# Expert eviction split over ScalarE and VectorE, and the next chunk's LayerNorm spread over other experts

## The edit

One part alters the order of the next chunk's LayerNorm: tile 2 is issued in expert 1, between the transposes of tiles 0 and 1, and tile 3 in expert 2, ahead of the transposes of tile 2. The other part splits the eviction: ScalarE scales both halves from PSUM into one of two buffers tmpev, and VectorE adds the 1024 columns to acc. A bank counts as free after the addition.

```diff
-                    for mt_ in ({0: (0, 1), 2: (2, 3)}.get(e_, ())):
-                        ln1_tap[mt_] = emit_ln1_tile(ch + 1, mt_)
-                    for mt_ in ({1: (0, 1), 2: (2,), 3: (3,)}.get(e_, ())):
-                        pre_ln[ch + 1] = emit_ln1_tr(mt_, ln1_tap[mt_])
+                    sched = {0: (("t", 0), ("t", 1)),
+                             1: (("r", 0), ("t", 2), ("r", 1)),
+                             2: (("t", 3), ("r", 2)),
+                             3: (("r", 3),)}
+                    for kind, mt_ in sched.get(e_, ()):
+                        if kind == "t":
+                            ln1_tap[mt_] = emit_ln1_tile(ch + 1, mt_)
+                        else:
+                            pre_ln[ch + 1] = emit_ln1_tr(mt_, ln1_tap[mt_])
...
+                last_tad = {0: None, 1: None}
                 for m in ((3, 2, 0, 1) if e_ == NE - 1 else (2, 3, 0, 1)):
-                    w0 = [tmm8, tw_m[m], racc_tok[m]]
+                    par = m % 2
+                    tsc_w = [tmm8, tw_m[m], last_tad[par]]
                     if prev_ev[m] is not None:
-                        w0.append(prev_ev[m])
-                    ta0 = p.op("vector", lambda e, m=m, e_=e_:
-                               e.scalar_tensor_tensor(acc[:, m, 0:512], pb[m * 2][:, 0:512],
-                                                      wsb[:, m * 4 + e_:m * 4 + e_ + 1],
-                                                      acc[:, m, 0:512], ALU.mult, ALU.add),
-                               waits=w0, inc="V")
-                    ta1 = p.op("vector", lambda e, m=m, e_=e_:
-                               e.scalar_tensor_tensor(acc[:, m, 512:1024], pb[m * 2 + 1][:, 0:512],
-                                                      wsb[:, m * 4 + e_:m * 4 + e_ + 1],
-                                                      acc[:, m, 512:1024], ALU.mult, ALU.add),
-                               inc="V")
-                    scale_prev[m] = ta1
-                    prev_ev[m] = ta1
-                    bank_free[m * 2] = ta0
-                    bank_free[m * 2 + 1] = ta1
+                        tsc_w.append(prev_ev[m])
+                    p.op("scalar", lambda e, m=m, e_=e_, par=par:
+                         e.activation(tmpev[:, par, 0:512], pb[m * 2][:, 0:512], AF.Copy,
+                                      scale=wsb[:, m * 4 + e_:m * 4 + e_ + 1]),
+                         waits=tsc_w)
+                    tsc1 = p.op("scalar", lambda e, m=m, e_=e_, par=par:
+                                e.activation(tmpev[:, par, 512:1024], pb[m * 2 + 1][:, 0:512], AF.Copy,
+                                             scale=wsb[:, m * 4 + e_:m * 4 + e_ + 1]),
+                                inc="Sc")
+                    scale_prev[m] = tsc1
+                    tad = p.op("vector", lambda e, m=m, par=par:
+                               e.tensor_add(acc[:, m, :], acc[:, m, :], tmpev[:, par, :]),
+                               waits=[tsc1, racc_tok[m]], inc="V")
+                    prev_ev[m] = tad
+                    last_tad[par] = tad
+                    bank_free[m * 2] = tad
+                    bank_free[m * 2 + 1] = tad
```

## What the kernel has to compute

```python
x = x + attn(layernorm(x))     # K, u, gates = xn @ Wk, xn @ Wugg; scan over time; @ Wout; inner residual
# experts, on x = layernorm(x):
router_probs = softmax(x @ Wr + br)
top_k_probs, top_k_idx = top_k(router_probs, 2);  top_k_probs /= sum(top_k_probs)
h = gelu(einsum('bsd,edf->bsef', x, W1) + b1)         # 1024 -> 4096, 4 experts
expert_out = einsum('bsef,efd->bsed', h, W2) + b2     # 4096 -> 1024
out = sum(expert_out[top_k_idx] * top_k_probs)
```

## Where the time went without the edit

| | us |
|---|---|
| median of 2 runs | 7042.6 |
| the two runs | 7005.58 and 7079.62 |
| the profiled execution, its own time | 6998.9 |
| span of its slowest core | 6997.4 |
| TensorE matmuls busy | 4952.9 (71%) |
| VectorE busy | 1516.6 (22%) |
| ScalarE busy | 1282.1 (18%) |
| mean granted clock, core 0 | 0.878 |

### Its profile

The page is one execution under the profiler, slowest core; times in us unless marked ns, Lnnn a source line. Parts: engine busy times, 40 slices in busy tenths (PEclk is TensorE's granted clock), DMA queues, the critical chain, the costliest instruction groups (busy, mean ns, idle before and its releaser), DMA issues.

```text
span 6997.4 us, 64304 instructions; the slowest of 8 cores (6957.3 to 6997.4 us)
## 1 busy us (share of the span) xinstructions
PE 4952.9 (71%) x22689; PEld 2221.1 (32%) x23137; DVE 1516.6 (22%) x3636; ACT 1282.1 (18%) x2134; POOL 297.5 (4%) x489
## 2 busy tenths in 40 slices
PE   0011111169887988798879887988888988898898
PEld 0000000024333433343334333434333433343344
DVE  2112222231123112411141115110421042104200
ACT  1000000021212121221122112221222122212121
POOL 0000000000000000000000000000000000000000
PEclk9965555579998999899989998999899998998899
DMA  4666666634341434144424342434233433334243
GB/s 127 168 204 225 223 223 228 228 104 156 127 169 67 151 132 167 70 144 132 144 96 146 127 150 97 142 125 167 97 127 128 148 128 107 135 123 154 97 148 129
DMA packets 337827, 1006.76 MB, mean 144 GB/s; under 512 B 87524, under 2 KB 120420, under 8 KB 276072
## 3 DMA queue, kind: packets, MB, share of 16 engines
q0 software_dynamic: 92736, 473.99, 19.8%
q1 hardware_dynamic: 123816, 440.54, 18.5%
q10 hardware_dynamic: 120960, 88.10, 3.9%
HBM read 897.69 MB, written 104.86 MB: 143 GB/s over the span
## 4 chain that ended last, share of the span: by engine, by line
PE 63%; DMA 15%; DVE 12%; issue 4%; ACT 4%; ACTq 1%; DVEq 1%; POOL 0%; SPq 0%; POOLq 0%
PE pb L831 25%; PE pb L791 25%; PE pb L534 10%; DMA sW<-h_sb 10%; PE pb L642 3%; DMA sWA<-h_sb 3%; DVE h_sb L296 2%; DMA slab<-sW 1%; DVE hneg L568 1%; DMA h_sb<-sWA 1%; DVEq L86 1%; ACTq L304 1%; DMA sWout<-h_sb 1%; DVE h_sb L293 1%; DVE stv L660 1%
## 5 line engine op out<-in xcount | busy, mean ns | idle before, releaser
L831 PE MATMUL pb<-slab,h_sb 128*128 128x512 bf16 x8025 | 1801.6, 385 | 128.1 <-ACT xnf L450 81.1
L791 PE MATMUL pb<-xnf2h,slab 128*128 128x512 bf16 x8023 | 1781.1, 381 | 52.5 <-DVE acc L843 25.9
L534 PE MATMUL pb<-xnf,slab 128*128 128x512 bf16 x3134 | 728.3, 391 | 1092.2 <-DMA slab<-sWA 1040.3
L831 PEld LDWEIGHTS pb<-slab,h_sb 128*128 128x128 bf16 x8192 | 808.1, 99 | 1118.9 <-issue 182.9
L791 PEld LDWEIGHTS pb<-xnf2h,slab 128*128 128x128 bf16 x8192 | 801.6, 98 | 1029.3 <-issue 84.3
L802 ACT ACTIVATE h_sb<-pb,b1s 128x512 bf16<-128x512 f32 x1024 | 703.9, 687 | 1621.8 <-PE pb L791 1611.2
L534 PEld LDWEIGHTS pb<-xnf,slab 128*128 128x128 bf16 x3200 | 314.4, 100 | 1505.3 <-issue 1166.1
L843 DVE SCALAR_TENSOR_TENSOR acc<-pb,wsb,acc 128x512 f32<-128x512 f32 x128 | 96.1, 751 | 2554.2 <-PE pb L831 2543.9
L553 ACT ACTIVATE ktile<-pb 128x512 f32<-128x512 f32 x128 | 76.6, 599 | 1487.0 <-DVE h_sb L296 891.5
L333 POOL DMA_DIRECT2D slab<-sW x256 | 165.7, 648 | 4213.9 <-PE pb L791 2013.6
L296 DVE CAST h_sb<-h_sb 128x2048 bf16<-128x2048 f32 x136 | 166.9, 1227 | 767.4 <-DMA sW<-h_sb 705.6
(11 more groups left out here) (131 smaller groups left out, 1884.5 us busy)
## 6 DMA issues: line engine op xcount, KB each, us to landing
slab<-sW SPq DMA_DIRECT2D x256, 1024.0 KB, 5.5
slab<-sW POOLq DMA_DIRECT2D x256, 1024.0 KB, 5.9
h_sb<-W SPq DMA_DIRECT2D x64, 1024.0 KB, 7.2
h_sb<-W POOLq DMA_DIRECT2D x64, 1024.0 KB, 7.5
sW<-h_sb ACTq DMA_DIRECT2D x128, 512.0 KB, 5.2
slab<-sWA SPq DMA_DIRECT2D x50, 1024.0 KB, 7.9
slab<-sWA POOLq DMA_DIRECT2D x50, 1024.0 KB, 8.3
x_sb<-x_in POOLq DMA_DIRECT2D x32, 512.0 KB, 6.2
```

Of the source, the lines that this page charges most:

```text
L534: e.matmul(pb[pbase + w][:, 0:512], lhsT=lhs_ap, rhs=xnf[:, kc, :], start=(kc == 0), stop=(kc == KC - 1)),
L791: e.matmul(pb[bk][:, 0:512], lhsT=slab[:, sl, (kc * 4 + jp) * 128:(kc * 4 + jp) * 128 + 128], rhs=xnf2h[:, kc, :], start=(kc == 0), stop=( ...
L831: e.matmul(pb[m * 2 + h][:, 0:512], lhsT=h1_sb[:, j, m * 128:(m + 1) * 128], rhs=slab[:, sl, jj * 1024 + h * 512:jj * 1024 + h * 512 + 512 ...
```

## Measured

Run time went up by 0.78%.

The changed kernel takes 1.0078 times as long as the kernel before, 95% interval 1.0051 to 1.0104: slower by about 0.8%, some 55 us.

A forecast was written before the change was run, and what follows sets the result against it. TensorE was taken to set the end, with the change acting on its short stops at expert borders. LayerNorm order -23, eviction +50 and table loads +7 gave +34 us on about 7000 to 7040: 7055 us, range 6995 to 7110.

The forecast's parts named there:

- The direction: Whole kernel: slower by +34 us, half a per cent, on times of about 7000 to 7040; chance 0.95 within 2%.
- The LayerNorm term: Borders inside experts 1 and 2: stops of 19.3 for 25.0 us, less 2.4 for slow restarts; -23 us over 7 chunks.
- The added table load: ScalarE: one more table load a chunk, about +7 us in all.
- The eviction term: 24 expert borders: later bank release and delayed first Gelus cost 2.1 us each, +50 us in all.
- the later restart: TensorE after an expert: bank 4 free after 2.8 us, where it now restarts after 1.08; +1.7 us a border.
- Gelus behind ScalarE's queue: Expert borders: ScalarE, held by the other evictions until about 5.5 us, delays the first Gelus; +0.4 us a border.
- The way it could have been clearly slower: 24 borders: stop halves the clock, Gelu queue stalls twice, 5 to 6 us each, about 7150 us; slower by over 2%: 0.03.
- The chunk's end: Four-expert end of a chunk: restart little delayed, since the next weights' transfer holds it as well.

## Looking back

### Why the prediction was right in direction and too small

**The main cause.** The eviction split over two engines delays each of the 24 expert borders. W1's first two groups of 8 matmuls fill the banks 4 and 5, and its third group needs the first Gelu; that group now starts about 9.1 us after W2's last weight load instead of 5.7 (4.9 after expert 1). Read over all cores, the way from W2's end to W1's end grew by 89.1 us per core, and the mean span by 62.7. Two paths end at the third group, and each alone costs almost the whole. ScalarE's path: 8 passes of 0.69 us, one started each 0.78 us, then 1.28 us of table load and the first Gelu; the third group comes at 9.07 us. The bank's path: two passes on ScalarE and a 1.23 us addition before bank 4 is free, a stop of 3.16 instead of 1.08 us, then a group, the table load and the Gelu; 7.9 us to the third group, and 8.7 where TensorE's clock falls for 3.4 us after the stop. With the banks counted as free as soon as ScalarE had read them, and all eight passes still on ScalarE, the third group still began at 9.07 us, and the kernel took 7096 to 7109 us. With half of the passes back on VectorE and the banks freed after the addition, it took 7068.6 us, as much as the changed kernel (7064.8 at best). With half of the passes back on VectorE and the banks freed when read, it took 6979.4 us, and the third group began at 5.8 us.

**The direction.** The forecast was +34 us, half a per cent, as -23 for the LayerNorm order, +50 for the eviction and +7 for table loads; 0.8% was measured, and the same three terms came out at -24, +83 and +7. The time given, 7055 us, lies 10 us below the shortest execution, 7064.8 us. The median over all executions, 7294.2 us, lies outside the range of 6995 to 7110 us, but so does that of the kernel before, 7308.2 us: the forecast stood on two times of it, 7005.6 and 7079.6 us, and had no term for what lengthens most executions of both kernels alike.

**The LayerNorm term held.** The forecast was that the borders of experts 1 and 2 would go from 25.0 us together to 19.3, less 2.4 us for a second restart at the lower clock: 23 us in all. Measured were 10.15 + 8.80 us in one chunk (19.2 us on average, for 24.6 before), and 24.3 us less from W1's end to W2's end. The reading that carried this was that transposes whose copies stand behind another tile's statistics on ScalarE wait for those statistics, so that moving a tile moves a wait rather than removing it. The order alone, with the old eviction, showed the same local gain (25.0 us).

**The added table load held.** About 7 us was forecast for one more table load a chunk. With the LayerNorm order alone the time from W2's last weight load to W1's third group after expert 1 rose from 4.90 to 5.74 us, 6.7 us in 8 chunks. A second load a chunk came with it (L394, 14 before and 21 after), within the 6.4 us that the statistics take on ScalarE.

**The eviction term was mis-sized.** This is the step that failed. It was forecast at 1.7 us for the later restart and 0.4 us for Gelus behind ScalarE's queue, 2.1 us at each of 24 borders, +50 us. Against the kernel with the LayerNorm order alone the third group starts 3.4 to 3.5 us later, 83 us in all. The restart came out at +2.08 us, since a pass took 0.69 us and not 0.63, and the hand-overs 0.56 us in all and not 0.3. The larger error is the 0.4: the eviction was taken to leave ScalarE at about 5.5 us, and that was set beside TensorE's restart. It leaves ScalarE at 6.3 us, and between that and the third group come the table load (1.28 us) and the first Gelu's own 0.69 us. In the kernel before the table load began after TensorE's first group, with ScalarE idle; now it begins after the last eviction. So TensorE's wait ahead of the third group rose from 0.54 to 1.73 us, by 1.19 and not 0.4. As waits the two terms add up (2.08 + 1.19 = 3.27 us, from 5.80 to 9.07 us); as costs they do not, for when either is taken away the other path still ends late. A queue is to be added up to the instruction that the waiting engine needs.

The Trainium skill, "ScalarE: Activation LUTs", section "What ACT_TABLE_LOAD costs", says that a per-partition pointer operand adds about 93 ns to an activation. The trace agrees: the eviction and the Gelu, each with such an operand, take 687 ns, the sigmoids without one 597 to 599 ns for the same 128 x 512. The pass of 0.63 us from which the forecast was made, a square in the statistics, has no such operand either.

The Trainium skill, "ScalarE: Activation LUTs", section "Table sets: the hidden batching unit", says that copy is a member of every table set. The trace agrees: the evictions cause no load, and where Gelus stand on both sides of them, as after expert 1 with the eviction alone changed, no load stands before the next Gelu either. The figure of 1283 ns for a load in the Trainium skill, "ScalarE: Activation LUTs", section "What ACT_TABLE_LOAD costs", is the trace's too. The drain of about 1380 ns that this section adds to each load is not seen here: borders with and without a load differ by 1.28 us (9.07 and 7.79), and the Gelu starts when the load ends.

**The way it could have been clearly slower.** It was that the stop at each border also halves the clock and the Gelus stall more, 5 to 6 us a border. The clock did fall, after 105 of 192 stops of 3.16 us (3.52 at most) and after none of 192 stops of 1.08 us. In the changed kernel most of that costs nothing, because TensorE then runs two groups slowly that would have waited for ScalarE anyway: in borders with 3.4 us at the lower level (1.2 GHz) the third group begins at 9.03 to 9.06 us, the same as without. Only where 6.8 us were spent there, at 27 of the 192 borders, does it rise, to 9.85.

**The chunk's end.** It was said that the restart there is held by the next weights' transfer and would change little: from W2's end to the next recurrence stage the stop is 6.03 us before and 5.92 after, on average.

**What stays open.** What the LayerNorm order alone saves is known roughly: the spans of its dies with a mean clock of 0.872 or more are about 15 us below those of the kernel before, give or take 10, and the local sums give 18 us. Whether a stop lowers the clock or not differs from border to border in one run, and what decides it was not tried.

### What to carry to other kernels

Moving a pass to an idle engine lengthens that engine's queue just when the bottleneck needs it: add up everything that stands in the queue to the instruction that the bottleneck waits for, a table load among it, and compare that sum with the release of the buffers. Where two paths end at the same wait within about a microsecond, taking either away shows nothing, and only a run that shortens both finds the cost. Sending only half of the banks, with those needed first among them, through the second engine, and freeing them at their last read, gave the time back (6979.4 for 7064.8 us). It gave no more than that: with the eviction left on VectorE and only the LayerNorm order changed, the third group starts at 5.7 us, and with this split at 5.8.

### What the runs showed of the hardware that was not expected

In these kernels a stop of TensorE was dearer where it lay later. In the changed kernel, stops of 3.16 us right after an expert, followed by two groups, left W1's remainder from the third group on at 51.4 us though the granted clock fell in 105 of 192 of them. Where the banks were freed as soon as ScalarE had read them, stops of 3.9 us lay behind those two groups. The clock fell at 183 of 192 borders, and the remainder took 1.2 to 1.6 us more on average, since the matmuls behind the stop, on which everything waits, ran in part at the lower level (1.2 GHz): 0.57 of the full clock over the next 4 us. So the release that came 2.2 us sooner made the kernel 31 us slower or more than the one that it was to mend.

The recurrence and the first chunk differ between kernels that do not touch them: the first chunk up to its first W1 matmul, with the casts, took 1475.6 us on average in the changed kernel's profile and 1492.3 us in that with the eviction alone. A difference of some 15 us between the spans of two profiles cannot be read as a cause in this kernel; sums taken at the borders, and means over many dies, can.
